# Layer 0 cross attention: from one key tile per step to cycles of two, with other PSUM banks

## The edit

The 288 steps become 144 cycles m of two key tiles. TensorE runs in a cycle: one piece of maxima, scores of tiles 2m and 2m + 1, a second piece of maxima, values of tiles 2m - 2 and 2m - 1, then "sums" and "y", and then k, q, v and "turn". Scores have four banks (0 to 3), the values' sum bank 4, and maxima, and all other products take turns on banks 5, 6 and 7. "y" is written in two column halves of 64 query rows, twice as many matmuls half as wide in their weights. The masked context maxima are read head by head. ScalarE's and VectorE's program orders follow the cycles. The tiles, the matmuls' operands and the sums are the same otherwise.

```diff
-        TURN_AT, SUMS_AT, SCALE_AT, Y_AT, REC_AT = 6, 1, 4, (5, 7), {2: (0, 1), 3: (2, 3)}
-        QUERY_AT, KEYS_AT = 0, {2: 0, 3: 1, 4: 2}
...
+        CYCLES, VALUE_STEPS, LEAD = Q * NT9 // 2, 5, 11
...
-        MAXIMA_AT = {0: (1, 2), 1: (1, 3), 2: (1, 4), 3: (1, 5), 4: (1, 6), 5: (1, 7), 6: (2, 8), 7: (2, 0), 8: (2, 1)}
-        NEGATED_AT = 5
...
+        ORDER = (8, 0, 1, 2, 3, 4, 5, 6, 7)
+        PIECES = [(q, i) for q in range(Q) for i in ORDER]
...
+        def slots_of(m):
+            return (2 * m, 2 * m + 1) if m < CYCLES else ()
+        def valued_in(m):
+            return (2 * m - 2, 2 * m - 1) if m else ()
+        def maxima_in(m):
+            return PIECES[2 * m + LEAD:2 * m + LEAD + 2]
+        def narrow_in(m):
+            if m == CYCLES:
+                return []
+            u, i = divmod(m, NT9)
             out = []
+            if u and i == 2:
+                out.append(("sums", 2 * u - 1, 0))
+            if u and i == 5:
+                out += [("y", 2 * u - 1, 0), ("y", 2 * u - 1, 1)]
+            if i == 6:
+                out.append(("sums", 2 * u, 0))
+            if i == 8:
+                out += [("y", 2 * u, 0), ("y", 2 * u, 1)]
             return out
+        def full_in(m):
+            if m == CYCLES:
+                return []
+            u, i = divmod(m, NT9)
+            step = {(0, 3): 0, (0, 4): 1, (0, 7): 2, (1, 3): 3, (1, 7): 4}.get((u % 2, i))
+            ahead_v = [("v", u // 2 + 1, step)] if step is not None and u // 2 + 1 < GROUPS else []
+            more = u + 1 < U
+            return {0: [("q", u + 1, 0), ("k", u + 1, 0)] if more else [],
+                    1: [("k", u + 1, 2), ("k", u + 1, 1)] if more else [],
+                    3: [("turn", 2 * u + 1, 0)] + ahead_v,
+                    4: ahead_v,
+                    6: [("q", u + 1, 1)] if more else [],
+                    7: ahead_v + ([("turn", 2 * u + 2, 0)] if more else [])}.get(i, [])
...
-        fills = [(misc[o], 6 + i % 2) for i, o in enumerate(others)]
-        fills += [(f"s{n}_{a}", (2 * n + a) % 3) for n in range(Q * NT9) for a in range(HN)] + [(f"o{q}", 3) for q in range(Q)]
-        fills += [(f"m{q}_{i}_{a}", 4 + a) for q, i in items for a in range(HN)]
+        turning = itertools.cycle((5, 6, 7))
+        pair_of = lambda piece: [(f"m{piece[0]}_{piece[1]}_{a}", next(turning)) for a in range(HN)]
+        fills = [(f"s{n}_{a}", 2 * (n % 2) + a) for n in range(Q * NT9) for a in range(HN)] + [(f"o{q}", 4) for q in range(Q)]
+        first = [(f"m{q}_{i}_{a}", 2 * (n % 2) + a) for n, (q, i) in enumerate(early + ahead[:1]) for a in range(HN)]
+        fills = first + fills
+        fills += [(misc[o], next(turning)) for o in opened + between]
+        for piece in ahead[1:]:
+            fills += pair_of(piece)
+        fills.append((misc["turn", 0, 0], next(turning)))
+        for m in range(CYCLES):
+            for piece in maxima_in(m)[:1]:
+                fills += pair_of(piece)
+            for piece in maxima_in(m)[1:]:
+                fills += pair_of(piece)
+            fills += [(misc[o], next(turning)) for o in others_in(m)]
+        fills += [(misc[o], next(turning)) for o in tail]
...
-                            ins = pe.matmul(out[:, a * D:(a + 1) * D], oT[:, x % 2, j * P:(j + 1) * P], wo[:, x // 2 % PAIRS, :], start=True, stop=True)
+                            for c in range(2):
+                                at = j * P + c * HD
+                                ins = pe.matmul(out[SIDE[c], a * D:(a + 1) * D], oT[:, x % 2, at:at + HD], wo[:, x // 2 % PAIRS, :],
+                                                start=True, stop=True, skip_group_check=True)
...
-                scores(0)
-                for n in range(Q * NT9):
-                    q, t = divmod(n, NT9)
-                    if n + 1 < Q * NT9:
-                        scores(n + 1)
-                    for m in maxima_in(q, t):
-                        maxima(*m)
-                    values(n)
-                    for o in others_in(q, t):
+                for m in range(CYCLES + 1):
+                    pieces = maxima_in(m)
+                    for p in pieces[:1]:
+                        maxima(*p)
+                    for n in slots_of(m):
+                        scores(n)
+                    for p in pieces[1:]:
+                        maxima(*p)
+                    straddles = m % NT9 == 5
+                    for n in valued_in(m):
+                        values(n)
+                        if straddles and n % 2 == 0:
+                            for o in narrow_in(m):
+                                other(*o)
+                    if not straddles:
+                        for o in narrow_in(m):
+                            other(*o)
+                    for o in full_in(m):
...
-                for n in range(Q * NT9):
-                    q, t = divmod(n, NT9)
-                    probabilities(n)
-                    if q and t == 0:
-                        heads_out(q - 1)
-                    if n:
-                        for o in others_in(*divmod(n - 1, NT9)):
-                            other(*o)
+                for m in range(CYCLES):
+                    u, i = divmod(m, NT9)
+                    probabilities(2 * m)
+                    if i == 5:
+                        heads_out(2 * u)
+                    probabilities(2 * m + 1)
+                    if u and i == 0:
+                        heads_out(2 * u - 1)
+                    for o in others_in(m):
+                        other(*o)
...
+                for m in range(CYCLES):
+                    u, i = divmod(m, NT9)
+                    pieces = maxima_in(m)
+                    for p in pieces[:1]:
+                        maxima(*p)
+                    if m:
+                        for o in others_in(m - 1)[-1:]:
                             other(*o)
+                    if u and i == 3:
+                        invert(2 * u - 1, 0)
+                        invert(2 * u - 1, 1)
+                    if u and i == 4:
+                        invert(2 * u - 1, 2)
+                        invert(2 * u - 1, 3)
+                        scale(2 * u - 1)
+                    if i == 7:
+                        invert(2 * u, 0)
+                        invert(2 * u, 1)
+                    if i == 8:
+                        scale(2 * u)
+                    if i == 3:
+                        negated(2 * u + 1)
+                    for p in pieces[1:]:
+                        maxima(*p)
+                    if u + 1 < U and i == 7:
+                        negated(2 * u + 2)
+                    if i == 7:
+                        invert(2 * u, 2)
+                        invert(2 * u, 3)
+                    for o in others_in(m)[:-1]:
+                        other(*o)
+                for o in others_in(CYCLES - 1)[-1:]:
...
```

More of the change, by code:

```diff
@@ L1 @@
+import itertools
 import numpy as np
@@ L756, in stage_l0_xattn @@
         Q, GROUPS = 2 * U, U // 2
-        TURN_AT, SUMS_AT, SCALE_AT, Y_AT, REC_AT = 6, 1, 4, (5, 7), {2: (0, 1), 3: (2, 3)}
-        QUERY_AT, KEYS_AT = 0, {2: 0, 3: 1, 4: 2}
-        VALUES_AT = {(0, 2): 0, (0, 3): 1, (0, 4): 2, (1, 2): 3, (1, 3): 4}
-        VALUE_STEPS = 5
+        CYCLES, VALUE_STEPS, LEAD = Q * NT9 // 2, 5, 11
         KCOLS = [(0, CH), (CH, CH), (S, LP)]
-        MAXIMA_AT = {0: (1, 2), 1: (1, 3), 2: (1, 4), 3: (1, 5), 4: (1, 6), 5: (1, 7), 6: (2, 8), 7: (2, 0), 8: (2, 1)}
@@ L764, in stage_l0_xattn @@
-        NEGATED_AT = 5
[L766 to L772, removed]
-            out = []
[L774 to L785, removed]
-            return out
+        ORDER = (8, 0, 1, 2, 3, 4, 5, 6, 7)
@@ L789, in stage_l0_xattn, with others_in @@
+        def others_in(m):
+            return narrow_in(m) + full_in(m)
         opened = [("k", 0, i) for i in range(3)] + [("q", 0, 0)]
         between = [("q", 0, 1)] + [("v", 0, i) for i in range(VALUE_STEPS)]
-        early = [(0, i) for i in range(9)]
-        ahead = [(1, 8), (1, 0), (1, 1)]
+        early, ahead = [(0, i) for i in range(9)], PIECES[9:LEAD]
         tail = [("sums", Q - 1, 0), ("y", Q - 1, 0), ("y", Q - 1, 1)]
-        others = opened + between + [("turn", 0, 0)] + [o for q in range(Q) for t in range(NT9) for o in others_in(q, t)] + tail
@@ L795, in stage_l0_xattn @@
-        misc = {o: f"{o[0]}{o[1]}_{o[2]}" for o in others}
-        items = early + ahead + [m for q in range(Q) for t in range(NT9) for m in maxima_in(q, t)]
-        fills = [(misc[o], 6 + i % 2) for i, o in enumerate(others)]
-        fills += [(f"s{n}_{a}", (2 * n + a) % 3) for n in range(Q * NT9) for a in range(HN)] + [(f"o{q}", 3) for q in range(Q)]
-        fills += [(f"m{q}_{i}_{a}", 4 + a) for q, i in items for a in range(HN)]
+        everything = opened + between + [("turn", 0, 0)] + [o for m in range(CYCLES) for o in others_in(m)] + tail
@@ new lines, in stage_l0_xattn @@
+        misc = {o: f"{o[0]}{o[1]}_{o[2]}" for o in everything}
```

(59 more changed lines are left out.)

## The computation

```python
def _L0_xattn_ref(x, latents, mask, g1, b1, g2, b2, Wq, Wkv, Wout):
    heads, dim_head = (16, 64)
    b, n, D = x.shape                       # 2, 1024, 256
    xn = layer_norm(x, g1, b1)
    ln_lat = layer_norm(latents, g2, b2)
    q = ln_lat @ Wq
    kv = jnp.concatenate([xn, ln_lat], axis=1) @ Wkv
    k, v = jnp.split(kv, 2, axis=-1)
...
    weight = jnp.einsum('bhld,bhnd->bhln', q * scale, k * scale)
...
    weight = jax.nn.softmax(weight.astype(jnp.float32), axis=-1).astype(q.dtype)
    out = jnp.einsum('bhln,bhnd->bhld', weight, v)
    out = out.transpose(0, 2, 1, 3).reshape(b, l, heads * dim_head)
    return out @ Wout
```

## Where the time went without the edit

| what | value |
|---|---|
| time, median of 3 runs | 3221.0 us (3219.51 to 3224.3) |
| span of the profiled execution | 3218.1 us |
| PE (TensorE matmul) busy in it | 2903.0 us, 90% |
| DVE (VectorE) busy | 1947.2 us, 61% |
| ACT (ScalarE) busy | 1462.2 us, 45% |
| POOL (GpSimd) busy | 1213.9 us, 38% |
| L1022 DVE, reduction of one head's maxima, x512 | 329.2 us, mean 685 ns |
| L964 ACT, exponential of one head's scores, x512 | 277.8 us, mean 594 ns |
| L838 POOL, addition of probabilities, x448 | 570.9 us, mean 1297 ns |
| L872 PE, values, x1152 | first at 214.1 us, last at 1169.1 us |

### One profiled run, no edit

How to read it: one execution, slowest core, us unless ns; L and a number is a source line. 1 busy time by engine, 2 the same in 40 slices (tenths; PEclk the granted TensorE clock), 3 DMA queues, 4 the chain that set the end, 5 groups by cost and what they waited for, 6 DMA issues and landing times. The chain is left out here.

```text
span 3218.1 us, 48918 instructions
## 1 busy us (share of the span) xinstructions
PE 2903.0 (90%) x18486; PEld 1956.3 (61%) x18486; DVE 1947.2 (61%) x3120; ACT 1462.2 (45%) x2408; POOL 1213.9 (38%) x1001
## 2 busy tenths in 40 slices
PE   7879999999999989999998695999687988899977
PEld 6745555555555548888884564999565665344355
DVE  6656676676676754224228774555457858667575
ACT  4334444444444444324324363777333625355564
POOL 0136666666666740000005441566233403112232
PEclk9979999999999989999998896999898999799989
DMA  3000000000000002112100005666200000000010
GB/s 98 17 1 1 1 1 1 1 1 1 1 1 1 1 19 63 46 33 59 46 14 32 22 2 187 204 200 197 78 1 19 1 10 2 1 1 1 1 34 27
DMA packets 108675, 115.03 MB, mean 36 GB/s; under 512 B 13859, under 2 KB 93758, under 8 KB 108446
## 3 DMA queue, kind: packets, MB, share of 16 engines
q1 hardware_dynamic: 94717, 98.18, 9.6%
q0 software_dynamic: 7488, 9.48, 1.6%
q10 hardware_dynamic: 6240, 4.26, 0.4%
HBM read 101.34 MB, written 11.47 MB: 35 GB/s over the span
## 5 line engine op out<-in xcount | busy, mean ns | idle before, releaser
L838 POOL TENSOR_TENSOR ws<-ws 128x512 f32<-128x512 f32 (+1 forms) x448 | 570.9, 1297 | 206.7 <-ACT ws L964 206.5
L1022 DVE TENSOR_REDUCE mxa<-ps 128x1 f32<-128x512 f32 x512 | 329.2, 685 | 289.6 <-PE ps L884 289.4
L964 ACT ACTIVATE ws<-ps 128x512 f32<-128x512 f32 x512 | 277.8, 594 | 278.6 <-PE ps L859 247.9
L872 PE MATMUL ps<-ws,v 128*64 128x512 f32 (+1 forms) x1152 | 311.6, 619 | 0.0
L3770 ACT ACTIVATE pT<-ps 128x1024 f32<-128x1024 f32 (+1 forms) x192 | 154.3, 811 | 130.6 <-PE ps L3687 130.1
L1221 POOL TENSOR_TENSOR x<-x,ys 128x256 f32<-128x256 f32 x16 | 11.8, 738 | 506.6 <-DVE ys L1432 506.6
L3783 DVE TENSOR_REDUCE mx<-ps 128x2 f32<-128x1024 f32 (+1 forms) x192 | 175.0, 950 | 42.6 <-PE ps L3674 35.9
L1876 POOL TENSOR_TENSOR e<-e,sm 128x1232 f32<-128x1232 f32 x48 | 107.9, 2248 | 173.1 <-DVE sm L2146 173.1
L2606 DVE TENSOR_TENSOR w_lo<-w2a,w_hi 128x2048 fp32r<-128x2048 f32 x39 | 89.4, 2293 | 100.9 <-ACT w_hi L2493 100.9
L2405 PE MATMUL ps<-xT,w1r 128*128 128x128 f32 x1248 | 148.1, 278 | 0.0
L2405 PEld LDWEIGHTS ps<-xT,w1r 128*128 128x128 f32 x1248 | 144.9, 195 | 0.0
(11 more groups left out here) (543 smaller groups left out, 7393.7 us busy)
## 6 DMA issues: line engine op xcount, KB each, us to landing
w1r<-in_f_w SPq DMA_DIRECT2D x39, 1024.0 KB, 5.1
w_raw<-in_c_h SPq DMA_DIRECT2D x32, 512.0 KB, 4.0
w2a<-in_f_w SPq DMA_DIRECT2D x8, 1024.0 KB, 13.0
w_raw<-in_c_w SPq DMA_DIRECT2D x32, 128.0 KB, 2.3
x<-in_x SPq DMA_DIRECT2D x1, 2048.0 KB, 8.4
moe_rows<-rowbuf ACTq DMA_DIRECT2D x4, 512.0 KB, 8.2
moe_acc<-x ACTq DMA_DIRECT2D x1, 2048.0 KB, 9.5
x<-moe_acc SPq DMA_DIRECT2D x4, 512.0 KB, 5.5
```

The source lines that it names most:

```text
L838: pool.tensor_tensor(now[0:r, :], now[0:r, :], pf[0:r, n % RING, a, :], ALU.add).then_inc(added.sem, 1)
L872: ins = pe.matmul(g.bk(3)[SIDE[a], :], v[0:r, u // 2 % 2, t, u % 2 * P + a * HD:u % 2 * P + (a + 1) * HD], pf[0:r, n % RING, a, :], start= ...
L964: act.activation(pf[0:r, n % RING, a, :], g.bk(bk.bank[f"s{n}_{a}"])[0:r, :], ACT.Exp, bias=bias)\
L1022: dve.tensor_reduce(mxa[:, q % 2, half, a, j:j + 1], g.bk(4 + a), AXX, ALU.max).then_inc(bk.release(f"m{q}_{i}_{a}"), 1)
```

## Forecast, written ahead of the run

The prediction took TensorE alone to bound the kernel in the changed stretch. Its 50 us saved, against 26 us of new waits for VectorE, gave net -24 us, 3197 us; it predicted 3196 us, range 3168 to 3217.

## Measured

| | before | after |
|---|---|---|
| time, median | 3220.3 us (4 runs) | 3246.2 us (4 runs, 3240.4 to 3248.2) |
| span of the profiled execution | 3218.1 us | 3244.1 us |
| first scores to last values of the stage | 208.9 to 1169.1 us | 201.7 to 1191.1 us |
| TensorE busy in it all | 2903.0 us | 2873.6 us |

A forecast was written before the change was run, and what follows sets the result against it.

The forecast's parts named there:

- The first term: TensorE's work in the stage: fewer changes of matmul form and y in half columns save 50 us in all.
- the second: New waits of TensorE for VectorE's negation before "turn": 16 units of 1.6 us make 26 us.
- TensorE alone sets the pace before: Between 230 and 1160 us TensorE is busy for 928.67 of 930.00 us, at full granted clock.
- a round trip between the matmul forms of scores and values costs 0.3 us, 43 us for 144: Between scores and values on TensorE: about 0.3 us a trip; cycles of two save 144 trips, 43 us.
- The whole gain of 50 us: TensorE's saving: 43 us from fewer round trips, and some 7 us more from y in half columns beside the values.
- VectorE's late negation costs 0.6 and 1.0 us a unit, 26 us: TensorE waits at "turn": 0.6 us in a unit's fourth cycle, about 1 us in its eighth; 26 us over sixteen units.
- three banks in turn only pass delays on: Shared banks of maxima and other products: three in turn pass each delay on; no size of its own.
- The rival told as the strongest: VectorE's delays block three shared banks in four of nine cycles, about 1 us each: 64 us against 50, 3235 us; slower 0.12.

## Review

### Why the prediction was wrong

The main cause of the 24 us: cycles of two key tiles took some 64 to 71 us off TensorE's work, but made it wait for VectorE for about 90 us more, with a further 9 us at half clock. By the account over the stage (each run of matmuls and each step between two, set against the 20th percentile of its kind), the unhindered work fell from 948 to 877 us, the waits rose from 10 to 101 us and the loss by half clock from 2 to 11 us: together 29 us longer. Some 7 us come back since the stage starts its scores earlier, at 201.7 instead of 208.9 us, and 4 us are added behind the stage.

The prediction set -50 us of work against +26 us of new waits. The first term was too small, but the step that failed is the second: new waits came to 91 us. The prediction counted only TensorE's wait for the negation before a turn, with too short a negation, and gave no number to the banks.

- **That TensorE alone sets the pace before: right.** It was busy for 928.67 of 930 us.
- **That a round trip between the matmul forms of scores and values costs 0.3 us, 43 us for 144: right.** In the kernel with the turns moved and the low half read first, one trip per cycle was put back: TensorE's unhindered work grew by 46.4 us, 0.32 us a trip. The kernel took 3222.8 us, 22.5 us more and not 46, since waits and half clock fell by 29 us. The Trainium skill, "TensorEngine Tiling (Array Packing)", section "Key Properties", says that a change of tiling mode drains TensorE; the steps of 0.33 and 0.34 us instead of 0.23 us in the trace before agree.
- **The whole gain of 50 us: too small.** It was 64 to 71 us by the account. Some 18 to 25 us, not 7, came from y in half columns beside the values and from the other products standing together, two to a cycle. The traces give y some 12 us of it: before, each of the 64 pieces of y added 1.06 us (1.58 us from the last values to the next scores, 0.52 us without it), 68 us in all; after, the whole y of each of the 32 chunks adds 1.73 us, 55 us in all.
- **That VectorE's late negation costs 0.6 and 1.0 us a unit, 26 us: the right place, the wrong size.** It was 1.4 and 1.5 us, 44.6 us in 31 waits. The negation is three small steps; the prediction took 1.26 us for them (1.14 us "and a little"), which is the second step with hardly anything for the others. In the same instance before, the three took 1.55 us, and 1.88 us on average over the stage. After, they take 2.57 us in the fourth cycle and 2.1 us in the eighth: one or two of them take 1.2 us each, and the end of such a step falls together with that of one of GpSimd's additions (1.24 us each), which now come four in a row without a pause. With the additions made over 8 columns of 512, the steps took 0.17 us each, the waits 2.9 us in all, and the kernel 3178.1 us, 68 us less than the changed kernel. So GpSimd's additions are what holds the steps up. They did so before too, where the second step took 1.11 us on average; how much four in a row add to that was not tried alone.
- **That three banks in turn only pass delays on: this was left without a number, and was a term of its own.** The second piece of maxima uses the bank of the last product of the cycle before, which VectorE read only after the two reductions of the first piece. In five of nine cycles the piece came 0.2 to 0.38 us late and the values 0.1 us behind it. Reading that product first, and nothing else, gave 3221.3 us, 25 us less than the changed kernel (21 us of it in the stage).
- **The clock: not foreseen.** Before, the granted clock stayed at 2.4 GHz between 230 and 1160 us. After, it fell to 1.2 GHz five times before the stage's last values, for 23.9 us in all, which makes up most of the 11 us of half clock in the account. Ahead of each of the five, TensorE had waited 1.4 to 2.6 us at a turn. Where the waits were gone (narrow additions, narrow reciprocals) there was no such fall in the stage.
- **The rival told as the strongest, 3235 us by delays of VectorE through the shared banks: the nearest to what happened,** with 3246 us, and it had been given 0.12. VectorE's delays did outweigh the gain. But the rival had them in four of nine cycles at 1 us each, 64 us, while the banks held the second piece up in five cycles by at most 0.38 us, some 33 us with the values behind it, and the turns made the larger part. VectorE's being behind could be read from the program order: in the eighth cycle it has four reductions (0.69 us each), four reciprocals (0.92 us), the negation and a low half, about 9 us of work, in a cycle for which TensorE needs 4.3 us for maxima, scores and values, 1.6 us for a v product and 0.6 us for the turn, together 6.5 us. On the average from 230 to 1160 us it was busy for only 68% before and 67% after.

That it is VectorE's lateness at those places, and not the cycles as such, is shown in three steps. With only the turns moved (3223.7 us), the 44.6 us of waits for the negation all but went, but 23.4 us came back as waits for the reductions of the context maxima, 18.6 us of them in the ninth cycle, so moving a wait is not the same as taking load away. With the turns moved and the low half read first the kernel took 3200.3 us, 0.993 of the kernel before (0.991 to 0.995), and still waited 30.7 us for these reductions, 25.7 us of it in the ninth cycle. With the reciprocals then narrowed to 8 columns of 128, it took 3159.8 us, 0.980 (0.979 to 0.982), and these waits were 3.0 us; the stage was 53 us shorter than before and started 8 us earlier.

What stays open: why the early scores start 7 us sooner. The first ten pieces of maxima have four banks there, not two, and the clock is at half for 6.8 instead of 20.5 us at that place, but neither was tried alone. Nor is it shown where the few us behind the stage come from.

### What to carry to other kernels

Where an engine is busy for all of a stretch and another for two thirds of it, a saving on the first is worth only what the second can follow: add up the second engine's work cycle by cycle, in its program order, up to each result that the first waits for, and hold it against the first's new, shorter cycle. When work is batched, its consumers' work is batched too: two tiles of probabilities at once gave GpSimd four additions in a row, and the short VectorE steps that a turn waits for ran into them. Take the length of such steps from all of their instances, and of the whole chain of them, not from one step of one instance: 1.88 us on average stood in the trace before, where 1.26 us was taken. Banks shared in turn between products of different readers tie the producer to the slowest place in the readers' order; put the read that frees the next bank first.

### What the runs showed of the hardware

- A VectorE step on 8 columns takes 0.17 us with the additions narrowed and up to 1.2 us while GpSimd adds in full (1.24 us an addition); it ends with the addition. The multiplication oT, with two operands in SBUF, took 0.69 us with the additions narrowed and up to 1.59 us in the changed kernel. Reductions from PSUM kept their 0.68 us in both, and reciprocals, with one operand in SBUF, their 0.92 us. The Trainium skill, "SBUF — State Buffer", section "SBUF: two separate sides", says that a VectorE instruction with two SBUF inputs or in a two-port mode and a GpSimd one lock a shared port pair for a whole instruction, so that the other is blocked. The traces agree for the steps with two SBUF inputs, at 1.2 against 0.17 us. The negating step L1091, which has one SBUF input, was held up as long; whether it ran in a two-port mode no run here shows.
- A wait of TensorE costs more than its idle row shows: the piece that waited 0.19 us by its row started 0.36 us late, and the values behind it another 0.1 us.
- In the changed kernel five of TensorE's waits of 1.4 to 2.6 us, in a stretch in which it was busy for 94% of the time, stood ahead of a fall of the granted clock from 2.4 to 1.2 GHz for 3.4 or 6.8 us; the other 18 waits of that length had none.
